# Queries projected in three groups, the later ones and the output bias inside step 0; query stack issued after step 1's keys

**Trace summary.** The page is one execution under the profiler, slowest core; times in us unless marked ns, Lnnn a source line. Parts: engine busy times, 40 slices in busy tenths (PEclk is TensorE's granted clock), DMA queues, the critical chain, the costliest instruction groups (busy, mean ns, idle before and its releaser), DMA issues.

```text
span 303.4 us, 6537 instructions
## 1 busy us (share of the span) xinstructions
PE 240.1 (79%) x2314; PEld 188.5 (62%) x2314; DVE 201.6 (66%) x548; ACT 146.8 (48%) x335; POOL 136.6 (45%) x142
## 2 busy tenths in 40 slices
PE   1499975799779999998878798676399887997950
PEld 1479655567568777876665575454188675776730
DVE  7865682866935778677987788779546434445586
ACT  5267552638429576675637454742125424425410
POOL 8574150601762308557060469420854474572400
PEclk9999996879989999999999958959789997999996
DMA  6936999577999997949488220400141230330045
GB/s 178 229 99 165 230 135 230 130 179 183 119 182 205 203 195 165 193 104 230 110 201 245 72 65 2 131 0 0 53 90 49 57 104 23 86 88 26 1 143 181
DMA packets 32625, 38.55 MB, mean 127 GB/s; under 512 B 4373, under 2 KB 28961, under 8 KB 32594
## 3 DMA queue, kind: packets, MB, share of 16 engines
q1 hardware_dynamic: 30674, 33.87, 50.4%
q0 software_dynamic: 1920, 4.27, 5.2%
HBM read 29.17 MB, written 9.94 MB: 129 GB/s over the span
## 4 chain that ended last, share of the span: by engine, by line
PE 56%; DVE 21%; DMA 9%; issue 7%; SPq 3%; ACT 3%; POOL 0%; POOLq 0%; DVEq 0%
PE bank L1331 11%; PE bank L971 6%; DVE negm L1460 6%; PE bank L1005 5%; PE bank L1032 4%; PE bank L1023 4%; DMA cx<-in_ctx_dram 4%; PE bank L994 4%; PE bank L1354 4%; PE bank L1055 2%; DMA bk_col<-in_L_xattn_bk_dram 2%; PE bank L1358 2%; PE bank L1013 2%; PE bank L1075 2%; DMA q_parts<-qp 2%
## 5 line engine op out<-in xcount | busy, mean ns | idle before, releaser
L1460 DVE TENSOR_REDUCE negm<-bank 100x1 f32<-100x361 f32 x128 | 63.7, 528 | 36.5 <-PE bank L1005 36.3
L781 ACT ACTIVATE probs<-bank 128x400 f32<-128x400 f32 (+1 forms) x96 | 45.6, 509 | 30.8 <-PE bank L1023 29.9
L1005 PE MATMUL bank<-kst,qst 115*100 115x361 bf16 x128 | 37.9, 335 | 10.0 <-DVE negm L1460 6.6
L649 POOL TENSOR_TENSOR kr<-kf,kp 128x362 f32<-128x362 f32 x14 | 12.6, 900 | 53.9 <-ACT kp L756 53.8
L1023 PE MATMUL bank<-qst,kst 115*128 115x100 bf16 (+1 forms) x384 | 33.7, 218 | 3.3 <-ACT qst L772 3.3
L1331 PE MATMUL bank<-w_experts,xTb 128*128 x120 | 33.8, 420 | 1.0 <-DVE xTb L1710 0.5
L1023 PEld LDWEIGHTS bank<-qst,kst 115*128 115x128 bf16 (+1 forms) x384 | 26.7, 114 | 11.5 <-ACT qst L772 4.3
L711 POOL DMA_INDIRECT expert_rows<-yr,row_out x20 | 20.2, 1010 | 27.4 <-DVE yr L1718 23.6
L705 POOL DMA_INDIRECT xg<-xn_rows,row_in x20 | 22.4, 1120 | 19.5 <-DVE row_in L1691 13.7
L1698 DVE TENSOR_TENSOR hid<-bank,sil 128x256 f32<-128x256 f32 (+1 forms) x28 | 11.8, 422 | 26.8 <-ACT sil L821 17.5
L821 ACT ACTIVATE sil<-bank 128x256 f32<-128x256 f32 (+1 forms) x28 | 10.8, 387 | 35.8 <-PE bank L1331 26.0
(11 more groups left out here) (190 smaller groups left out, 484.9 us busy)
## 6 DMA issues: line engine op xcount, KB each, us to landing
kst<-k_parts SPq DMA_DIRECT2D x32, 271.5 KB, 4.7
w_experts_raw<-in_L_ffn_w_dram SPq DMA_DIRECT2D x24, 256.0 KB, 5.3
k_parts<-kp SPq DMA_DIRECT2D x14, 271.5 KB, 7.0
cx<-in_ctx_dram SPq DMA_DIRECT2D x8, 256.0 KB, 6.3
yb<-expert_rows SPq DMA_DIRECT2D x8, 200.0 KB
kst<-k_parts SPq DMA_DIRECT2D x16, 90.5 KB, 6.0
qst<-q_parts SPq DMA_DIRECT2D x7, 200.0 KB, 8.7
q_parts<-qp SPq DMA_DIRECT2D x4, 300.0 KB, 4.3
```

What stands on the lines that cost most here:

```text
L781: act.activation(probs[g % 2][0:rows, c, :], s_bank[c][0:rows, 0:GQ], ACT.Exp, scale=SCALE).then_inc(s_exp, 1)
L1005: pe.matmul(bank[banks[h]][0:SQ, 0:SK], queries(b, 0, ROWS, h), kst[b.odd][0:ROWS, h, 0:SK], start=True, stop=True).then_inc(s_m_mm, 1)
L1460: ve.tensor_reduce(negm[:, h:h + 1, 0], bank[banks[h]][0:SQ, 0:SK], AX_X, ALU.max, negate=True).then_inc(s_m_rd, 1)
```

**Timings so far.**

- median of 3 runs: 304.77 us (303.3 to 305.94)
- profiled execution: 305.18 us, its span 303.4 us
- TensorE matmul busy: 240.1 us (79%)
- VectorE busy: 201.6 us (66%)
- ScalarE busy: 146.8 us (48%)
- GpSimd busy: 136.6 us (45%)
- chain that ended last: TensorE 56%, VectorE 21%, DMA 9%, issue 7%

**Task.**

```python
def _L0_xattn_ref(x1, x2, Wq, bq, Wk, bk, Wv, bv, Wo, bo):
    ...
    Q = split_heads(x1 @ Wq + bq, SQ)
    K = split_heads(x2 @ Wk + bk, SK)
    V = split_heads(x2 @ Wv + bv, SK)
    scores = jnp.einsum('bhqd,bhkd->bhqk', Q, K) / jnp.sqrt(jnp.asarray(HEAD_DIM, Q.dtype))
    attn = jax.nn.softmax(scores, axis=-1)
    ctx = jnp.einsum('bhqk,bhkd->bhqd', attn, V)
    ctx = ctx.transpose(0, 2, 1, 3).reshape(B, SQ, D_MODEL)
    return ctx @ Wo + bo
...
x = x + _L0_xattn_ref(_layernorm(x, axis=-1), ctx_1024, ...)
x = x + _L0_ffn_ref(_layernorm(x, axis=-1), ...)
```

**Modification.** The queries are projected in three groups: sequence 0, 1 to 3, and 4 to 7. Group 0 comes ahead of the first keys, group 2 moves into step 0 with its transposes, its normalisation and its cut, which now runs on GpSimd. The product for the output bias moves into step 0 as well, and the bias is added to each sequence's rows apart. x is loaded in three pieces, and the loads and key transfers of the opening are reordered. GpSimd fills the shift rows of the second query stack later. SyncE issues the second query stack in step 1 behind that step's keys instead of ahead of the context load. The maxima of sequence 0 use banks 2 and 3, and those of sequence 1 banks 4 and 5 only.

```diff
-        first_max_banks = [4 + h % 2 for h in range(H)]
-        sel_banks = (0, 1, 2, 0)
-
-        first_mt_bank, *mt_bank = [b[ONES:ONES + PARTS, 0:HM * SQ // 2].bitcast(BF16) for b in (bank[3], bank[7], bank[0])]
...
+        QUERIES = [range(1), range(1, HB), range(HB, B)]
...
+            sp.dma_start(x_all[:, 0, :], x[0]).then_inc(d_x[0], 16)
             sp.dma_start(wkv_sb[:, 0, :, :], wk.rearrange("(c p) n -> p c n", p=P)).then_inc(d_wkv[0], 16)
             sp.wait_ge(s_const, 2)
             load_ctx(at(0))
-            for first, last in ((0, 96), (96, SQ)):
-                sp.dma_start(x_all[first:last, :, :], x[:, first:last, :].rearrange("b q d -> q b d")).then_inc(d_x, 16)
-            sp.dma_start(wkv_sb[:, 1, :, :], wv.rearrange("(c p) n -> p c n", p=P)).then_inc(d_wkv[1], 16)
             sp.dma_start(wq_sb[:, :, :], wq.rearrange("(c p) n -> p c n", p=P)).then_inc(d_wq, 16)
             sp.dma_start(bq_col[:, :], bq.rearrange("(c p) -> p c", p=P), allow_slow_non_contiguous=True).then_inc(d_bias, 16)
             sp.dma_start(bk_col[:, :], bk.rearrange("(c p) -> p c", p=P), allow_slow_non_contiguous=True).then_inc(d_bias, 16)
             load_ctx(at(1))
+            load_x(1)
+            sp.dma_start(wkv_sb[:, 1, :, :], wv.rearrange("(c p) n -> p c n", p=P)).then_inc(d_wkv[1], 16)
+            load_ctx(at(2))
+            load_x(2)
             sp.dma_start(wo_sb[:, :, :], wo.rearrange("(c p) n -> p c n", p=P)).then_inc(d_late, 16)
             sp.dma_start(bv_col[:, :], bv.rearrange("(c p) -> p c", p=P), allow_slow_non_contiguous=True).then_inc(d_late, 16)
             sp.dma_start(bo_rows[:, :], bo.partition_broadcast(SQ)).then_inc(d_late, 16)
             sp.dma_start(rw_sb[:, :, :], router_w.rearrange("(c p) e -> p c e", p=P)).then_inc(d_late, 16)
             sp.dma_start(eb_row[:, :], expert_bias.partition_broadcast(SQ)).then_inc(d_late, 16)
-            load_ctx(at(2))
             load_ctx(at(3))
             sp.wait_ge(s_kones, 2)
             store_k(at(0), 0)
+            stack_k(at(0), 0)
             store_k(at(0), 1)
-            stack_k(at(0), 0)
+            stack_k(at(0), 1)
+            store_k(at(1), 0)
             store_q(0, 0)
-            store_k(at(1), 0)
             store_q(0, 1)
-            stack_k(at(0), 1)
             store_k(at(1), 1)
             stack_q_parts(0)
             stack_k(at(1), 0)
...
             def iteration(i, weights):
-                if i.n == 1:
-                    stack_q_parts(1)
                 if i.n + 4 < B:
                     load_ctx(i.plus(4))
+                if i.n == 1:
+                    for m in range(KC):
+                        store_q(1, m)
                 stack_k(i.plus(2), 0)
                 if i.n + 3 < B:
                     for m in range(KC):
...
                 if weights is not None:
                     load_weights(weights)
                 stack_k(i.plus(2), 1)
-                if i.n == 0:
-                    for m in range(KC):
-                        store_q(1, m)
+                if i.n == 1:
+                    stack_q_parts(1)
...
+            def cut_query(g, m):
+                cols = query_cols(g)
+                gp.wait_ge(s_qf, KC * g + m + 1)
+                gp.tensor_tensor(qr[:, m, cols], qf[:, m, cols], qp[:, 0, m, cols], ALU.subtract).then_inc(s_qcut, 1)
+                gp.wait_ge(s_qcut, 2 * m + 1)
+                gp.tensor_copy(qp[:, 1, m, cols], qr[:, m, cols]).then_inc(s_qcut, 1)
+                gp.wait_ge(s_qcut, 2 * m + 2)
+                gp.tensor_tensor(qp[:, 2, m, cols], qr[:, m, cols], qp[:, 1, m, cols], ALU.subtract).then_inc(s_qp, 1)
...
+            ones_rows(0)
+            gp.wait_ge(s_kones, 1)
+            rstd_of(1, QUERIES[0])
+            gp.wait_ge(s_rstd, 1)
+            gp.wait_ge(s_xn, 1)
+            ones_rows(1)
+            gp.wait_ge(s_kones, 2)
...
+            split_part(at(0), 0)
+            rstd_of(2, QUERIES[1])
+            gp.wait_ge(s_rstd, 2)
+            split_part(at(0), 1)
+            split_k(at(1))
+            split_k(at(2))
+            rstd_of(3, QUERIES[2])
+            gp.wait_ge(s_rstd, 3)
+            gp.memset(qst[1][ONES:ONES + PARTS, :, :].bitcast(F32), 0.0).then_inc(s_noshift, 1)
+            gp.wait_ge(s_noshift, 1)
+            numbers()
+            gp.wait_ge(s_iota, 5)
+            split_k(at(3))
+            for m in range(KC):
+                cut_query(2, m)
+            split_k(at(4))
             cut_weights(E, KC * 2 + 1)
             split_k(at(5))
             split_k(at(6))
...
             wkv_hi(0)
+            xn_transposed(0)
             ctx_hi(at(0))
-            wkv_hi(1)
             act.wait_ge(d_bias, 32)
+            for m in range(KC):
+                query(0, m)
             act.wait_ge(s_bk_mm, 1)
             act.activation(bk_order[:, :], bank[0][:, 0:KC], ACT.Copy).then_inc(s_bk, 1)
             act.wait_ge(s_bk, 1)
             evacuate_k(at(0), 0)
             evacuate_k(at(0), 1)
             ctx_hi(at(1))
-            xn_transposed(0)
-            evacuate_k(at(1), 0)
-            query(0)
-            evacuate_k(at(1), 1)
-            xn_transposed(1)
-            act.wait_ge(s_const, 4)
-            evacuate_v(at(0))
             for n in range(G):
                 first_stack(n)
+            evacuate_k(at(1), 0)
+            xn_transposed(1)
+            wkv_hi(1)
+            for m in range(KC):
+                query(1, m)
+            evacuate_k(at(1), 1)
+            act.wait_ge(s_const, 3)
+            evacuate_v(at(0))
             ctx_hi(at(2))
-            query(1)
+            act.wait_ge(s_const, 4)
             evacuate_v(at(1))
-            for m in range(KC):
-                evacuate_k(at(2), m)
+            evacuate_k(at(2), 0)
+            evacuate_k(at(2), 1)
...
             ctx_transposes(at(0))
+            xn_transposes(0)
+            for m in range(KC):
+                query(0, m)
             pe.wait_ge(d_bias, 32)
             pe.wait_ge(s_reorder, 1)
             pe.matmul(bank[0][:, 0:KC], reorder[:, :], bk_col[:, :],
...
                 project_k(at(0), m)
             pe.wait_ge(s_bk, 1)
             ctx_transposes(at(1))
-            xn_transposes(0)
+            pe.wait_ge(s_select, 1)
+            pe.wait_ge(s_qf, KC)
+            for n in range(G):
+                select_heads(n)
             project_k(at(1), 0)
+            pe.wait_ge(s_sel_ev, G)
+            xn_transposes(1)
             for m in range(KC):
-                query(0, m)
+                query(1, m)
             project_k(at(1), 1)
-            pe.wait_ge(s_bv, 1)
-            for c in range(KC):
-                mm = pe.matmul(m_bank[1][0:SQ, 0:D], bv_wide[:, c, :], wo_sb[:, c, :], start=(c == 0), stop=(c == KC - 1))
-            mm.then_inc(s_bias_mm, 1)
-            xn_transposes(1)
             pe.wait_ge(s_wkv_lo, 2)
             project_v(at(0))
-            pe.wait_ge(s_select, 1)
-            pe.wait_ge(s_qf, KC)
             pe.wait_ge(s_xt, 2 * KC)
-            for n in range(G):
-                select_heads(n)
-            pe.wait_ge(s_bias, 1)
-            ctx_transposes(at(2))
-            pe.wait_ge(s_sel_ev, G)
-            for m in range(KC):
-                query(1, m)
-            pe.wait_ge(s_ct_lo, 3 * KC)
-            pe.wait_ge(s_noshift_first, 1)
-            pe.wait_ge(s_noshift, 1)
             for h in range(H):
                 if h % HM == 0:
                     pe.wait_ge(d_kst[0][h // HM], 16 * len(RUNS))
                 max_scores(at(0), h, first_max_banks)
+                if h == 0:
+                    ctx_transposes(at(2))
                 if h in (1, 3, 5):
                     project_v(at(1), [h // 2])
+                if h == 8:
+                    pe.wait_ge(s_ct_lo, 3 * KC)
                 if h in (8, 10):
                     project_k(at(2), (h - 8) // 2)
                 if h == H - 2:
+                    pe.wait_ge(s_qf, 2 * KC)
                     shift_transpose(at(0), 0)
-            pe.wait_ge(s_qf, 2 * KC)
+            pe.wait_ge(s_noshift_first, 1)
+
+            def bias_product():
+                pe.wait_ge(s_bv, 1)
+                pe.wait_ge(s_qf, 3 * KC)
+                for c in range(KC):
+                    mm = pe.matmul(g_bank[1][0:SQ, D:2 * D], bv_wide[:, c, :], wo_sb[:, c, :], start=(c == 0), stop=(c == KC - 1))
+                mm.then_inc(s_bias_mm, 1)
...
+                        pe.wait_ge(s_k_ev, 4 * KC)
+                        xn_transposes(2)
                     scores(i, g, 1)
                     maximum(1)
+                    if g == 3 and i.n == 0:
+                        bias_product()
+                        pe.wait_ge(s_bias, 1)
+                    if g == 2 and i.n == 0:
+                        for m in range(KC):
+                            query(2, m)
...
-            def maxima_and_shifts(b, before=False, banks=max_banks):
-
-                for h in range(H):
```

(174 more changed lines are left out.)

30 lines of the change are left out of this document (6 added, 24 removed).

**Outcome.** The kernel now needs 1.6% more time.

The changed kernel takes 308.95 us (median of 10 runs, 307.43 to 310.85) against 304.12 us (10 runs): ratio 1.0165, 95% interval 1.0119 to 1.0210. It is slower by 4.8 us where 5.0 us of gain were forecast.

A forecast was written before the change was run, and what follows sets the result against it. The prediction took chains between engines, not one engine, to bound the kernel where the change acts. It summed 2 + 3.5 = 5.5 us off, less about 0.5 given back, to 299.8 us, range 295 to 305.

The forecast's parts named there:

- The opening, forecast 7 us shorter: Before the first row maxima: earlier biases save about 2 us, work moved out about 5 us; maxima start near 27 us.
- Only about 2 us of those 7 survive: Step 0: query stack issued at about 31 to 33 us, so its wait grows and about 2 us of gain remain.
- the late stack as the way to a slower kernel: Step 0: maxima 3 us later, lower TensorE clock, added 4.4 us lie bare; about 308 us; chance of slower 0.10.
- zero net: Step 0: about 4.4 us of added TensorE work, against two VectorE query cuts that held TensorE about as long.
- Step 1 shorter by 3.5 us: Step 1: the 1.94 us context wait goes and the 2.58 us bias addition is split into idle time; about 3.5 us off.
- about 0.5 us given back later: In the sum: about 0.5 us is taken back from the 5.5 us of gain.
- about 0.4 us of VectorE each: Later steps: each pays about 0.4 us of VectorE, mostly hidden.
- the wait of 2.86 us before the change: Step 0: step 1's maxima wait 2.86 us for data, the query stack and keys, issued only from 33.43 and 36.85 us.

The follow-up runs named there:

- the eight traces: One of the kernel before, one of it with the new opening order, two of the changed kernel, four of the changed kernel with one or both transfer orders altered.
- The second trace: The changed kernel run once more with no edit, for another trace: 307.11 us, span 305.2 us.
- The first trace: The changed kernel as first traced, in a run 1.2% longer than its median: 312.76 us, span 310.9 us.

**Why the prediction was wrong.**

**The main cause.** SyncE issues the first query stack (the queries' parts, read back from DRAM stacked for the score product) too late, behind two round trips of the first sequence's keys (stored to DRAM, waited for, loaded back), and TensorE, which the shorter opening brings to step 0 five microseconds earlier, waits for that stack and the keys behind it. The wait in step 0 was 2.86 us before the change and 9.11 and 6.68 us in two traces after it. With the old order of these transfers put back and all the rest of the change kept, the wait was 1.50 us (1.39 to 2.41 in the three traces with that order) and the kernel took 303.26 us instead of 308.95: ratio to the kernel before 0.9945 (0.9887 to 1.0002) instead of 1.0165. That one order turns the change from about half a per cent faster, an interval that just includes no change, to 1.65% slower.

**The opening, forecast 7 us shorter: right in kind and nearly in size.** The row maxima of the first sequence began at 27.45 us instead of 33.41, and step 0 at 38.73 and 38.53 instead of 43.54. Earlier biases and the work taken out of the opening do what was expected.

**"Only about 2 us of those 7 survive", the rest lost to a longer wait in step 0: right in kind, too hopeful by 0.8 and 3.4 us.** I saw the two round trips and estimated that the stack would be issued at 31 to 33 us. It was issued at 33.59 and 36.41. From the stack's issue to the next sequence's maxima, which need it and the keys behind it, take 13.5 to 15.8 us in the eight traces (the shortest ended on VectorE and not on a transfer), so the issue sets these maxima to within some 2 us: 48.04 and 50.67 us, against 49.24 before. Between 1.2 us gained and 1.4 us lost is left. With the old order put back 6.2 us were left. I had the late stack as the way to a slower kernel, with 308 us, and gave it 0.10; that 308 us lies near the measured time is in part luck, since it kept step 1's gain, which was lost.

**Work moved into step 0 at "zero net": wrong by about 2 us.** Without its wait for DMA, step 0 took 24.17 and 23.59 us instead of 21.93. The forecast set 4.4 us of added products against waits on VectorE that would go; they went only in part.

**Step 1 shorter by 3.5 us, with about 0.5 us given back later: the step that failed by most.** Steps 1 to 3 together were to become 3 us shorter; they took 57.05 and 56.58 us instead of 55.51, so 4.5 and 4.1 us are missing here. The gain in step 1 is real. With the context load ahead of the second query stack, and the bias added in pieces of 0.52 us instead of 2.58 us at once, step 1 fell from 21.80 to 16.84 us. Steps 2 and 3 then took 40.2 and 39.7 us instead of 33.7. The stack's 1.4 MB go out at the end of step 1 and keep the DMA engines full from 86 to 121 us, together with the keys, the contexts and the first expert's weights, and step 3 waits 2.8 to 3.3 us for its keys. The forecast had taken the stack out of step 1 without asking where its bytes go, and priced the later steps at about 0.4 us of VectorE each. Moving it did not settle it: put back where it was, it cost a context wait of 3.9 us in step 1 and a longer step 2; issued 7 us earlier, it lengthened step 2 to 24.18 us in a trace of a longer run. Steps 1 to 3 took 55.5 to 57.9 us in all eight traces; the two traces of the kernel before, one with its own opening order and one with the new, took 55.51 and 56.90, so no placement that was tried wins there, and the worst, at 57.87, loses 1 us against the second of these two. That the loss moves with the stack is shown; that the DMA engines' load is its cause is read from the traces and was not tested apart.

**The sum.** Forecast were -2 us for the opening with its wait, 0 for the rest of step 0, -3.5 for step 1 and +0.5 later: -5.0. The second trace against that of before: opening -5.0, wait in step 0 +3.8, rest of step 0 +1.7, step 1 -5.0, steps 2 and 3 +6.0, the rest +0.3: +1.8 us of span. The first trace: -4.8, +6.3, +2.2, -5.0, +6.5, +2.3: +7.5 us. The median difference of 4.8 us lies between the two, and the wait in step 0 is the largest term that separates them. Steps 2 and 3 are the term furthest from the forecast in both; the order of the opening is the one whose repair was measured.

**What stays open.** The prediction took the wait of 2.86 us before the change as one for data; that trace ties it to nothing, and only traces of later runs tie this wait to the keys' transfer. What the change is worth without the late issue is known only to within a per cent (0.9945, interval 0.9887 to 1.0002, and 0.9948, 0.9904 to 0.9991, with the second stack put back too). The traces with the old opening order begin step 1 by 4.3 us earlier than before the change, and not all of that arrives at the end. An order in which the second stack costs nothing was not found. From step 4 to the end the eight traces take 176.3 to 181.8 us, and that spread was not followed up.

**What to carry to other kernels.**

When an engine is made to arrive earlier, look at what it meets there: the gain holds only if the transfer it will wait for is issued earlier too, and a queue that issues in program order, behind waits, delays every transfer that stands after a wait, however long its data have been ready. So put stores that are ready ahead of a wait for a round trip. And a burst of transfers that is moved out of a step needs a place where the DMA engines have room: count the bytes of the next steps before booking the gain.

**What the runs showed of the hardware.**

The same order of transfers cost 5.7 us in one kernel and 0.2% (interval -0.2% to 0.6%) in another whose step 0 starts some 5 us later. In the first TensorE waited 6.68 to 9.11 us with it and 1.39 to 2.41 us without it; in the second 3.19 us with it and 2.86 us without it. The cost of a late issue is only what sticks out behind the engine's own arrival.

TensorE's clock was not the same after every wait. From the stack's issue to the end of the wait of 9.11 us the granted clock was 0.80 of full speed (2.4 GHz), so part of it ran at the lower level of 1.2 GHz, and the first six products of the key projection behind it took 2.25 us. With the opening's order of before put back, it had stayed at 1.00 up to the end of a wait of 1.50 us, and the same six took 1.28 us. But the six took 2.25 us in the kernel before, too, after a wait of 2.86 us; and with the second stack's order put back as well they took 2.25 us after a wait of 1.39 us, where the clock had been at 0.50 from 38.5 to 43.6 us. So this cost does not set the changed kernel apart from the one before. The Trainium skill, "TensorE: Matmul & The Clock Gate", Part 1, says that a gate with these two levels follows how busy the array has been; the trace of the 9.11 us wait agrees, with 1.00 in the 8.4 us before the stack's issue and 0.80 after it, and why the clock was low around the wait of 1.39 us the runs do not show.

While the second query stack was under way, all DMA engines were busy at 109 to 139 GB/s for some 12 us, against 349 and 393 GB/s in the best slices of the same window. Twelve microseconds of full engines for 1.4 MB would explain why no place in these steps took it for nothing.

With the late second stack, TensorE also stood still for 1.1 to 1.7 us in the middle of a group of value products in three traces (1.68, 1.68 and 1.11 us), with nothing in the profile that released it. What it waited for is not known.
